# Attention with row maxima in spare contraction rows: four transpositions and two spreading DMAs a task in place of one and eight

## What was changed

The maxima of a task are laid out as four tiles of eight values for each query, and each tile is transposed on its own, so that `m_rows` holds 8 rows of 512 in place of 32 rows of 128. Two DMAs, one for each half of the partitions, then write the spare rows; before it was eight. `nm_p` has a ring of 2 in place of 6, and GpSimd waits for the transposition two tasks back. `ones_k` and `m_rows` share a tensor. In `plan`, the transpositions are counted with 436 ns in place of 109, ScalarE's copy with 512 columns in place of 128, and the spread with 3600 ns in place of 2400; the orders of all engines are made anew from that.

```diff
--- before.py
+++ after.py
@@ -50,8 +50,10 @@
 ONES_LOADS = 16 * RTILES
 MCOLS = PARTS * JP
 ROWS = KROWS + MCOLS
-NMROWS = TILES * RTILES * MCOLS
-SPREADS = 16 * RTILES * TILES
+NMROWS = RTILES * MCOLS
+SPREADS = 16 * RTILES
+NMRING = 2
+MCOL_BASE = 32
 VW = HD + 1
 EXPERTS = 8
 HID = 1024
@@ -207,8 +209,8 @@
             at, pe, mode = at + 1, begins + max(w * PE_COLUMN + PE_FIXED, PE_LEAST) + masks, "pair"
         elif kind == "turn":
             pe_order.append(("turn", turn[1], None, banks, after))
-            pe, mode = begins + TURN_NS / TILES, "turn"
-            on_act(("turn", turn[1], None, banks[0]), pe + PE_TO_ACT, P * ACT_COLUMN + ACT_FIXED, banks[0])
+            pe, mode = begins + TURN_NS, "turn"
+            on_act(("turn", turn[1], None, banks[0]), pe + PE_TO_ACT, CW * ACT_COLUMN + ACT_FIXED, banks[0])
             rows[turn[1]] = act + SPREAD_NS
             sp_order.append((act, "spread", turn[1]))
             if turn[1] + FETCH < KRING:
@@ -242,7 +244,7 @@
 ACT_COLUMN, ACT_FIXED = 1 / 1.4, 112
 DVE_COLUMN, DVE_FIXED = 1 / 0.96, 65
 PE_TO_ACT, PE_TO_DVE, ACT_TO_PE, DVE_TO_PE = 212, 212, 168, 135
-NM_NS, CUT_NS, NORM_NS, SPREAD_NS, LOAD_NS = 100, 1150, 700, 2400, 2600
+NM_NS, CUT_NS, NORM_NS, SPREAD_NS, LOAD_NS = 100, 1150, 700, 3600, 2600
 PACE = 5.69
 MOST_BIAS, SMALL_BIAS = -233.34, 1204.49
 VALUES_BIAS, VALUES_STEP, VALUES_AGAIN = 1557.84, 14.18, 1579.51
@@ -722,10 +724,10 @@
     later_h = sb("later_h", [P, RTILES, P], F32R)
     mx = sb("mx", [P, QRING, RTILES, JP, TILES, CHUNKS])
     nm = sb("nm", [P, QRING, RTILES, JP, TILES])
-    nm_p = sb("nm_p", [P, QRING, P], F32R)
+    nm_p = sb("nm_p", [P, NMRING, TILES, P], F32R)
     l_inv = sb("l_inv", [P, 2, TILES, JH, 1])
-    ones_k = sb("ones_k", [MCOLS, JP, CW])
-    m_rows = sb("m_rows", [NMROWS, 2, P])
+    small_rows = sb("small_rows", [2 * MCOL_BASE, 2, CW])
+    ones_k, m_rows = small_rows[MCOL_BASE:MCOL_BASE + MCOLS, :, :], small_rows[0:NMROWS, :, :]
 
     masks_in, ones_in, pad_set, pv_zero = sem("masks_in"), sem("ones_in"), sem("pad_set"), sem("pv_zero")
     k_in = [sem(f"k_in{r}") for r in range(KRING)]
@@ -773,11 +775,9 @@
                 sp.wait_ge(act_read, ACT_AT["turn", n, None])
                 for r in range(RTILES):
                     rows = slice(r * RT + KROWS, r * RT + ROWS)
-                    for t in range(TILES):
-                        first = (t * RTILES + r) * MCOLS
-                        sp.dma_start(q_aug[rows, n % QRING, :, t * P:(t + 1) * P].bitcast(F32),
-                                     m_rows[first:first + MCOLS, n % 2, :].unsqueeze(1)
-                                     .broadcast_to([MCOLS, JP, P])).then_inc(rows_in[n % QRING], 16)
+                    sp.dma_start(q_aug[rows, n % QRING, :, :].bitcast(F32),
+                                 m_rows[r * MCOLS:(r + 1) * MCOLS, n % 2, :].unsqueeze(1)
+                                 .broadcast_to([MCOLS, JP, CW])).then_inc(rows_in[n % QRING], 16)
 
             sp.dma_start(ones_k[:, :, :], a["ownrows"]).then_inc(ones_in, 16)
             load_queries(0)
@@ -860,8 +860,10 @@
             def turn(n, banks, after):
                 pe.wait_ge(cut_done, 2 * (n + 1))
                 banks_read(after)
-                nc.tensor.transpose(bank(banks[0])[:, 0:P], nm_p[:, n % QRING, :].bitcast(F32), a["id_f"][:, :])\
-                    .then_inc(turn_done, 1)
+                for t in range(TILES):
+                    mm = nc.tensor.transpose(bank(banks[0])[:, t * P:(t + 1) * P], nm_p[:, n % NMRING, t, :].bitcast(F32),
+                                             a["id_f"][:, :])
+                mm.then_inc(turn_done, 1)
 
             def norm(n, banks, after):
                 pe.wait_ge(act_read, ACT_AT["out", n, None])
@@ -913,7 +915,7 @@
                 if n >= 2:
                     act.wait_ge(rows_in[(n - 2) % QRING], SPREADS * ((n - 2) // QRING + 1))
                 act.wait_ge(turn_done, n + 1)
-                nc.scalar.activation(m_rows[:, n % 2, :], bank(from_bank)[0:NMROWS, 0:P], ACT.Copy)\
+                nc.scalar.activation(m_rows[:, n % 2, :], bank(from_bank)[0:NMROWS, :], ACT.Copy)\
                     .then_inc(act_read, 1)
 
             def take_out(n):
@@ -969,7 +971,7 @@
 
         @block.gpsimd
         def _(pool):
-            nc.gpsimd.memset(nm_p[:, :, :].bitcast(F32), 0.0).then_inc(pad_set, 1)
+            nc.gpsimd.memset(nm_p[:, :, :, :].bitcast(F32), 0.0).then_inc(pad_set, 1)
             pool.wait_ge(pad_set, 1)
             pool.wait_ge(masks_in, 32)
             nc.gpsimd.tensor_copy(id_h[:, :, :].rearrange("p h c -> p (h c)"), o_sb[:, 0, 0:RTILES * P])\
@@ -978,9 +980,11 @@
                 .then_inc(masks_cut, 1)
 
             def cut(n):
-                hi, lo = [nm_p[:, n % QRING, 0:NMROWS]
-                          .rearrange("p (t r n b) -> p n r b t", r=RTILES, n=PARTS, b=JP)[:, m] for m in range(PARTS)]
+                hi, lo = [nm_p[:, n % NMRING, :, 0:NMROWS]
+                          .rearrange("p t (r n b) -> p n r b t", r=RTILES, n=PARTS, b=JP)[:, m] for m in range(PARTS)]
                 pool.wait_ge(nm_done, n + 1)
+                if n >= NMRING:
+                    pool.wait_ge(turn_done, n - NMRING + 1)
                 nc.gpsimd.tensor_copy(hi, nm[:, n % QRING, :, :, :]).then_inc(cut_done, 1)
                 pool.wait_ge(cut_done, 2 * n + 1)
                 nc.gpsimd.tensor_tensor(lo, nm[:, n % QRING, :, :, :], hi.bitcast(F32), ALU.subtract).then_inc(cut_done, 1)
```

## The computation

```python
def _L0_attn_ref(x, Wq, Wk, Wv, Wo):        # x is [1, 4096, 256]
    ...
    q = q * cos + _rotate_every_two(q) * sin
    k = k * cos + _rotate_every_two(k) * sin
    scores = jnp.einsum('bhqd,bhkd->bhqk', q, k) * scale
    ...
    scores = scores + mask[None, None]
    attn = jax.nn.softmax(scores.astype(jnp.float32), axis=-1).astype(q.dtype)
    out = jnp.einsum('bhqk,bhkd->bhqd', attn, v)
    out = out.transpose(0, 2, 1, 3).reshape(B, S, D)
    return out @ Wo.T
```

## Baseline

| | before |
|---|---|
| time, median of 3 runs | 2024.79 us (2024.62 to 2025.74) |
| span of the profiled execution | 2020.1 us |
| TensorE (PE) busy | 1865.9 us, 92% |
| VectorE (DVE) busy | 1653.3 us, 82% |
| ScalarE (ACT) busy | 1367.6 us, 68% |
| GpSimd (POOL) busy | 243.2 us, 12% |
| 200 to 250 us (front of attention): PE, DVE, ACT busy; granted clock | 42.70, 39.65, 25.79 us; 0.81 |
| 1000 to 1200 us (its middle): the same | 197.93, 187.57, 157.42 us; 1.00 |

### One profiled run, no edit

The page is one execution under the profiler, slowest core; times in us unless marked ns, Lnnn a source line. Parts: engine busy times, 40 slices in busy tenths (PEclk is TensorE's granted clock), DMA queues, the critical chain, the costliest instruction groups (busy, mean ns, idle before and its releaser), DMA issues. The chain is left out here.

```text
span 2020.1 us, 37035 instructions
## 1 busy us (share of the span) xinstructions
PE 1865.9 (92%) x13128; PEld 940.6 (47%) x13128; DVE 1653.3 (82%) x2905; ACT 1367.6 (68%) x2739; POOL 243.2 (12%) x219
## 2 busy tenths in 40 slices
PE   7837888898899999999999999999999998889998
PEld 4524333343444443444444344544444334658886
DVE  5967888898899999989999999989999911548886
ACT  3422555575677778877777878787777896666553
POOL 4720000000000000000000000000000000854442
PEclk9976888898999999989999999999999999989999
DMA  5862000000003000000120000001000003212330
GB/s 170 229 183 68 26 18 18 18 4 15 18 19 88 18 9 10 10 1 11 42 48 17 10 10 1 11 16 28 2 2 2 1 2 121 93 50 94 105 104 32
DMA packets 61020, 87.11 MB, mean 43 GB/s; under 512 B 10196, under 2 KB 34260, under 8 KB 60856
## 3 DMA queue, kind: packets, MB, share of 16 engines
q1 hardware_dynamic: 60856, 84.90, 14.3%
HBM read 58.19 MB, written 20.97 MB: 39 GB/s over the span
## 5 line engine op out<-in xcount | busy, mean ns | idle before, releaser
L939 DVE TENSOR_REDUCE mx<-banks 128x1 f32<-128x512 f32 (+3 forms) x2304 | 1311.4, 638 | 147.2 <-PE banks L847 116.6
L909 ACT ACTIVATE prob<-banks 128x512 f32<-128x512 f32 (+3 forms) x2304 | 1114.7, 595 | 354.9 <-PE banks L823 273.1
L882 PE MATMUL banks<-prob,v_all 128*17 128x512 f32 (+3 forms) x4608 | 576.9, 574 | 0.0
L847 PE MATMUL banks<-k_aug,q_aug 48*128 48x512 f32 (+3 forms) x2304 | 515.8, 443 | 54.8 <-POOL later_h L977 28.7
L823 PE MATMUL banks<-q_aug,k_aug 52*128 52x512 f32 (+3 forms) x2304 | 523.5, 452 | 44.2 <-DMA q_aug<-m_rows 40.2
L823 PEld LDWEIGHTS banks<-q_aug,k_aug 52*128 52x128 f32 x2304 | 228.6, 189 | 437.8 <-ACT prob L909 277.2
L847 PEld LDWEIGHTS banks<-k_aug,q_aug 48*128 48x128 f32 x2304 | 232.7, 190 | 307.9 <-ACT prob L909 202.4
L984 POOL CAST nm_p<-nm 128x16 fp32r<-128x16 f32 x32 | 6.8, 212 | 1454.2 <-DVE nm L945 1454.2
L882 PEld LDWEIGHTS banks<-prob,v_all 128*17 128x17 f32 x4608 | 77.3, 95 | 153.0 <-ACT prob L909 83.3
L855 PEld LDWEIGHTS banks<-id_h,later_h 64*128 64x128 f32 x1024 | 95.7, 195 | 2.8
L855 PE MATMUL banks<-id_h,later_h 64*128 64x128 f32 x1024 | 95.4, 260 | 0.0
(11 more groups left out here) (117 smaller groups left out, 1377.9 us busy)
## 6 DMA issues: line engine op xcount, KB each, us to landing
parts_scratch<-p SPq DMA_DIRECT2D x64, 256.0 KB, 4.1
w_s<-in_w SPq DMA_DIRECT2D x16, 1024.0 KB, 5.4
xs<-in_x SPq DMA_DIRECT2D x16, 512.0 KB, 4.5
q_aug<-parts_scratch SPq DMA_DIRECT2D x64, 128.0 KB, 2.5
k_aug<-parts_scratch SPq DMA_DIRECT2D x64, 128.0 KB
cs<-in_rope SPq DMA_DIRECT2D x8, 512.0 KB, 5.8
q_aug<-parts_scratch SPq DMA_DIRECT2D x64, 64.0 KB, 2.6
k_aug<-parts_scratch SPq DMA_DIRECT2D x64, 64.0 KB
```

What stands on the lines that cost most here:

```text
L847: mm = nc.tensor.matmul(bank(banks[r])[:, 0:width], q_aug[rows, n % QRING, b, t * P:(t + 1) * P], k_aug[rows, b, key_slot(n, kc)[0], 0:wid ...
L882: mm = nc.tensor.matmul(pv[32 * j:32 * j + VW, q0:CW], v_all[:, g, kb, j, :], prob[:, s % PROBS, j, q0:CW], start=(kb == 0), stop=(s == LA ...
L909: nc.scalar.activation(prob[:, s % PROBS, j, q0:CW], bank(from_bank)[:, q0:CW], ACT.Exp, scale=float(HD) ** -0.5).then_inc(act_read, 1)
L939: nc.vector.tensor_reduce(mx[:, n % QRING, r, b, t, kc:kc + 1], bank(from_bank)[:, 0:unit_width(i)], AX_X, ALU.max).then_inc(dve_read, 1)
```

## Forecast, written ahead of the run

Attention was taken to be short of ready work from 150 to 600 us, with TensorE full behind that. Gain 28 us, less 11 on PE and 1 on ACT, makes 16 us: 2009 us, range 1994 to 2027.

## On the chip

Run time went down by 1.1%.

The changed kernel takes 2001.84 us (median of 4 runs, 1996.1 to 2008.02) against 2024.70 (median of 4): 22.9 us less, a ratio of 0.9889 with a 95% interval of 0.987 to 0.9908. The profiled execution of the changed kernel took 2008.02 us, the longest of the four, and the two profiled spans are only 14.0 us apart (2020.1 and 2006.1); sums read from the two profiles are therefore a few us short of the gain by the medians.

What follows compares the result with a forecast made beforehand.

Steps and rivals of the forecast that it cites:

- Each wait consists of eight serial issues, and two wide ones cost what two narrow ones do, so the rows come 4 us earlier: Front of attention: two issues replace eight, rows some 3 us behind the copy, not 7; 8 waits, 32 us at most.
- 28 us net from the waits: PE's 40.2 us of waits for spread rows at the attention front: 28 us counted as gained, after VectorE's share.
- Three more transpositions and the wide copy cost 12 us: Per attention task: 0.34 us more PE in 32 tasks, 11 us; ACT's longer copy adds 1 to 2 us.
- The new order hides most of what is left of the wait, and this is inside the 28: Attention front: plan reckons the spread at 3.6 us and puts other products ahead, maybe hiding most of the remaining 8 us.
- VectorE takes part of the gain back: Attention front: VectorE, 39.7 us busy of 50, returns part of the gain as waits for banks; no separate size.
- The other side, a wide issue that grows with its bytes, 2034 us: Spread at the front: wide issue grows, plan fits banks worse, little stall goes, PE's 11 us stay; about 2034 us; slower 0.14.

Runs made afterwards that it cites:

- the first four experiments: New kernel in old order 2012.03 us; old kernel in new order 2027.6; old kernel with three more transpositions and wide copy 2040.78; new kernel with eight DMAs 2030.64.

## Afterwards

### Why the prediction was right, and what it sized wrong

The main cause of the gain: the row maxima of a task are spread by two DMAs in place of eight, and TensorE waits for these rows at the front of the attention block. TensorE's waits for them fell from 40.2 us to 12.1. With the eight DMAs put back and all else left as changed, the wait was 40.2 us again and the kernel took 2030.64 us against 2026.53 of the kernel before; with two DMAs its ratio is 0.9889. The number of DMAs alone is worth 28 us. The change as a whole gained 22.9 us; 2009 us was forecast, 15.7 less than before, and 2001.84 was measured.

- *Each wait consists of eight serial issues, and two wide ones cost what two narrow ones do, so the rows come 4 us earlier.* Right. An issue takes 637 ns at the median narrow and 643 wide, with four times the bytes. From the end of the copy to the first score product the second task needed 7.0 us and now needs 3.2; 3 was forecast. The Trainium skill, DMA: Bandwidth & Descriptors, section Rules for kernel authors, says that issuing from several engines "only saves sequencer issue time". That this time was the bound here the trace shows (5.81 of 7.0 us); no run issued from a second engine.
- *28 us net from the waits*: up to 32 from the issues, most of the remaining 8 hidden by the new order, some taken back by VectorE. The wait fell by 28.1 us, but that this is the forecast number is in part luck, for the parts are others. The fewer DMAs took 27.8 off it (45.6 us with eight and 17.8 with two, both with four transpositions in the old order), the new order 5.7 (17.8 to 12.1), and the longer chain in front of the spread put 5.4 on (40.2 to 45.6), which the forecast had left out. In time the fewer DMAs are worth 27.6 us in the old order (ratio 0.9936 with two, 1.0073 with eight) and 28 in the new (0.9889 and 1.0029, which is 0.9860), and the order is the same on both sides each time.
- *Three more transpositions and the wide copy cost 12 us.* About right in the old order, where they cost the kernel before 14.8 us (1.0051 to 1.0095 as a ratio). The estimate counted PE's own time, 0.34 us in each of 32 tasks, and left out that in the first eight tasks both the transpositions and the copy delay the spread: with them added and all else as before the wait for the rows rose by 5.4 us.
- *The new order hides most of what is left of the wait, and this is inside the 28.* This is the step that was sized wrong, and with it the sum. With four transpositions and two DMAs but the old order the kernel took 2012.03 us, a ratio of 0.9936; the order adds some 9.6 us to that, give or take 5. That on top of the 28, less the 3 us by which the transpositions were dearer than counted, is about the missing 7 us. The order's share hangs on the plan's constant for the spread, 3600 ns in place of 2400: with that alone put back the ratio was 0.9957, and with only the other constants put back 0.9906. The prediction took the truer constant as hiding some of a wait of 8 us. The wait did fall by 5.7 us with the order, but that is not all of it: the kernel with the spread constant alone put back and the one with it alone kept had nearly the same wait, 12.5 and 13.0 us, and were 11 us apart (2014.06 and 2003.0). In the slower one TensorE was busy 16.0 us longer for the same matmuls, at a mean granted clock of 0.76 against 0.84 from 150 to 330 us. The prediction did not look at the clock at all. Why one order gets the higher clock stays open.
- *The order by itself* is worth nothing: the kernel before, with one transposition, eight DMAs and the new constants, measured 1.0011 (0.9997 to 1.0025). With four transpositions it is worth some 9 us, with eight DMAs (1.0073 in the old order, 1.0029 in the new, which also differ in the layout of the maxima) as with two. So the parts do not add up term by term: with the new order the transpositions cost 1.0029 / 1.0011, about 4 us, with the old one 15. Why the order helps only a kernel with four transpositions is not settled.
- *VectorE takes part of the gain back.* Not where it was looked for. From 150 to 330 us it simply got busier, from 141.6 to 158.5 us of 180, and the longest group of PE's waits for it stayed at 4 us. What was given back was lost in the full middle: the lead of 27 us at the eighth task was 16 at the last. 24 tasks x 0.34 us of transpositions would be 8 of these 11, by my estimate. It is not the DMAs' part: the kernel with four transpositions and the new order, but eight DMAs, is 25 us behind the changed one at the eighth task and still 23 at the last (517.1 against 541.9, 1608.5 against 1631.6).
- *The other side, a wide issue that grows with its bytes, 2034 us.* Did not come about: 643 ns against 637.

### What to carry to other kernels

When a consumer waits for several small transfers that one queue issues in a row, count the issues and not the bytes: here each cost 0.64 us whether it wrote 4 KB or 16, and reshaping the data with three more transpositions so that two did the work of eight paid 28 us for a price of 4 to 15. Work that is put into the chain in front of such a wait costs there by its latency, and behind it by the engine's own time. Where a fixed order is made from constants, look at such a constant again when the path that it describes changes: 3600 in place of 2400 ns for a spread that now takes about 3200 was worth about 10 us. Only these two values were tried, so it is not shown that the truer one is the better; and the same constants gave the kernel before nothing. Two kernels that wait equally long can still differ by their clock, so compare TensorE's busy time for the same matmuls as well as its waits.

### What the runs showed of the hardware

- Behind a long wait TensorE runs at the low clock for some time. In the kernel before, around the third task's wait of 5.08 us (221 to 226 us), the granted clock by 8 us stretches is:

```profile
216.00:224.00 8.00, 3.98 (x35) 1.84 (x31) 7.96 (x16) 0.86 (x2) 0.44 (x2) 0.87 0.02 5
224.00:232.00 8.00, 5.26 (x20) 1.70 (x22) 3.39 (x6) 3.15 (x6) 0.00 (x0) 0.50 0.37 104
232.00:240.00 8.00, 8.00 (x36) 2.83 (x38) 4.97 (x8) 4.24 (x8) 0.00 (x0) 0.56 0.00 1
240.00:248.00 8.00, 7.53 (x51) 2.50 (x50) 7.39 (x12) 6.74 (x14) 0.00 (x0) 1.00 0.00 0
```

  It falls to 1.2 GHz (0.50) around the wait and is wholly back at 2.4 GHz (1.00) only from 240 us on, though PE was busy all of 232 to 240 us. In the timeline a pair of products takes 0.79 us just behind the wait and 0.50 when the clock is back. The Trainium skill, TensorE: Matmul & The Clock Gate, section What's actually happening, has these two levels and lets recent activity choose between them; the trace agrees. That such a wait costs the program more than its length is not shown: 28.1 us less wait by the fewer DMAs made the kernel 28 us faster.
- The scatter between runs of one kernel goes for the most part with the mean clock; which is the cause is not shown. The kernel before ran 18 times beside the first four experiments: the runs at a mean clock of 0.954 or 0.955 took 2021.5 to 2023.4 us, those at 0.948 to 0.950 took 2027.6 to 2030.6. The changed kernel's four runs had 0.958, 0.963, 0.964 and 0.968, with 2008.0, 2001.7, 2002.0 and 1996.1 us. The nine runs of the changed kernel with eight DMAs are less clear: at 0.956 they took 2029.4 to 2035.6 us.
- A DMA from four partitions with 128 columns, broadcast over two rows, and one with 512 columns take the same time to issue (637 and 643 ns). The wide one seems to land later: from the end of the last issue to the product it was, in the second task, 1.8 us (187.97 to 189.77) against 1.2 (190.54 to 191.71), and 1.2 again in the changed kernel with eight narrow DMAs.
- ScalarE's copy from PSUM costs by its columns and not by its partitions: 8 x 512 took 0.58 us, 32 x 512 in the experiment with the wide copy 0.59, 32 x 128 took 0.26.
